# Expert blocks one iteration behind the first scores, routing of a fourth group inside iteration 0, and the last additions of four groups in one place

### What does this kernel compute?

```python
# x: [32, 256, 128]; 16 heads of 8; 8 experts, 2 of them for each token; hidden size 256; float32
xn = layernorm(x)
q, k, v = (xn @ Wq.T + bq), (xn @ Wk.T + bk), (xn @ Wv.T + bv)      # in 16 heads
attn = softmax(where(causal, q @ k.T / sqrt(8), -inf))
attention = (attn @ v) @ Wo.T + bo

probs = softmax(xn @ w_router)
top_vals, top_idx = top_k(probs, 2)
gates = top_vals / sum(top_vals)                                    # onto the two experts of a token
y = (silu(xn @ w1[e]) * (xn @ w3[e])) @ w2[e]                       # of expert e
experts = sum of gate * y over a token's two experts
shared = silu(xn @ sw1) * (xn @ sw3) @ sw2

out = x + attention + experts + shared
```

### What does the change do?

The blocks of group n are computed in iteration n+1 in place of n. Routing runs three groups ahead in place of four, so three groups are routed before the loop and the fourth, with its table, in iteration 0. The first four groups have token buffers of their own (two of them lie in tiles that are used later). The transposes of iteration 0 and the projections of its queries and keys come earlier in the prologue; the stacks' start moves from GpSimd to ScalarE and the split of the experts' weights to VectorE in iteration 0. The additions of groups 12 to 15 stand together in iteration 17, three of them with buffers of their own for the results.

```diff
-    AHEAD = 4
+    AHEAD = 3
+    RING = 4
...
+        def xn_of(r):
+            return xn[r if r in (2, 3) else r % 2]
+
+        def rows_left(engine, r):
+
+            old = r - 2 if r >= 6 else r - 4
+            engine.wait_ge(scattered[old % BATCH], 16 * CHOICES * NT * (old // BATCH + 1))
...
+        def yl_of(m):
+            return yl[:] if m <= GROUPS - BATCH else yl_last[m - (GROUPS - BATCH + 1)]
...
         def finals(n):
 
-            return [m for m in ((n - AHEAD,) if n < GROUPS else (n - AHEAD, n - AHEAD + 1) if n == GROUPS
-                                else (n - AHEAD + 1,)) if m >= 0]
+            m = n - BATCH - 1
+            return [m] if 0 <= m < GROUPS - BATCH else list(range(m, GROUPS)) if m == GROUPS - BATCH else []
...
# SyncE
-                if m > 0:
+                if m > GROUPS - BATCH:
+                    sp.wait_ge(kq_scores, BEATS * (GROUPS - 1))
+                elif m > 0:
                     sp.wait_ge(fin_done, FINAL * m)
...
+            stack(0, 0)
+            stack(0, 1)
             for e in range(E):
                 sp.dma_start(w2s[:, e], w2[e].rearrange("(a p) d -> p a d", p=P)).then_inc(d_w2, 16)
...
-            clear_rows(0)
-            load_blocks(0, 0, PER)
...
-                if p < GROUPS:
-                    load_blocks(p, 0, PER - 2)
-                    stack(p, 0)
-                    load_blocks(p, PER - 2, PER)
+                    if n == 0:
+                        stack(p, 0)
+                    load_blocks(n, 0, PER - 2)
+                    if 0 < n and p < GROUPS:
+                        stack(p, 0)
+                    load_blocks(n, PER - 2, PER)
...
-            load_results(GROUPS - 1)
-            store(GROUPS - 1)
...
# GpSimd
+            def shared_lo():
+
+                pool.wait_ge(wexp_hi, 1)
+                nc.gpsimd.tensor_tensor(w13lo[:, 6:9], raw13[2], w13hi[:, 6:9].bitcast(F32), ALU.subtract)\
+                  .then_inc(wsh_split, 1)
...
+            inverse_deviation(3)
+            x_lo(1)
+            shared_lo()
             for t in range(NT):
                 scatter(0, t)
-            token_rows(2)
-            inverse_deviation(3)
             for t in range(NT):
                 scatter(1, t)
...
-            for t in range(NT):
-                scatter(3, t)
...
# VectorE
                 dve.wait_ge(rstd_done, l + 1)
-                if l >= 2:
-                    dve.wait_ge(xT_full, l - 1)
-                    dve.wait_ge(scattered[l % 2], 16 * CHOICES * NT * (l // 2))
+                if l >= 4:
+                    dve.wait_ge(xT_full, l - 1 if l >= 6 else l - 3)
+                    rows_left(dve, l)
...
-            choose(3)
-            count_chosen(3)
-            norm_apply(4)
-            gate(3)
-            places(3)
...
-            for part in range(TABLE_PARTS):
-                table(0, part)
...
+                    if n == 0 and b in (12, 14):
+                        expert_lo(b // 2 - 6)
+                    if n == 0 and b == 15:
+                        values_start(1)
...
# TensorE
-                    if b == 1 and blocks:
-                        block_tokens(n, 0)
-                    if blocks and b in (2, 5, 8, 11, 14):
-                        block_up(n, b // 3, of)
-                    if blocks and b in (3, 6, 9, 12, 15):
-                        block_hidden(n, b // 3 - 1)
+                    if b == 1 and pairs:
+                        block_tokens(a, 0)
+                    if pairs and b in (2, 5, 8, 11, 14):
+                        block_up(a, b // 3, of)
+                    if pairs and b in (3, 6, 9, 12, 15):
+                        block_hidden(a, b // 3 - 1)
...
```

More of the change, by code:

```diff
@@ L104, in program @@
         vareps, rstd = sb("vareps", [P, NT]), sb("rstd", [P, NT])
-        xn = [sb(f"xn{i}", [P, NT, ROW]) for i in range(2)]
+        xn_own = [sb(f"xn{i}", [P, NT, ROW])[:] for i in range(2)]
         xT = [sb(f"xT{i}", [P, T]) for i in range(AHEAD + 1)]
@@ L108, in program @@
         xTlo = [sb(f"xTlo{i}", [P, T], F32R) for i in range(2)]
-        res_all = sb("res", [P, AHEAD, NT, D])
-        res = [res_all[:, i] for i in range(AHEAD)]
+        res_all = sb("res", [P, RING, NT, D])
+        res = [res_all[:, i] for i in range(RING)]
         qkhi = [sb(f"qkhi{i}", [P, T], F32R) for i in range(2)]
@@ L168, in program @@
         ones, later0, bv_rows = on[:, 0], on[:, 1], on[:, 2]
-        xin = xin_own + [hidS[0][:, i].rearrange("p (t d) -> p t d", d=D) for i in range(2)]
+        xin = xin_own + [hidS[2][:, i].rearrange("p (t d) -> p t d", d=D) for i in range(2)]
+        xn = xn_own + [own[:].rearrange("p a t -> p (a t)")[:, 0:NT * ROW].rearrange("p (t d) -> p t d", d=ROW)
+                       for own in (hidS[1], oT)]
         def xin_of(l):
             return xin[l if l in (2, 3) else l % 2]
+        def xn_of(r):
[3 more added lines that the diff above has]
+            engine.wait_ge(scattered[old % BATCH], 16 * CHOICES * NT * (old // BATCH + 1))
+        yl_last = [own[:, 2 * i:2 * i + 2].bitcast(F32).rearrange("p c (t d) -> p c t d", d=D)
+                   for own, i in ((qst[0], 0), (qst[0], 1), (kst[0], 0))]
+        def yl_of(m):
+            return yl[:] if m <= GROUPS - BATCH else yl_last[m - (GROUPS - BATCH + 1)]
         ptflat = pt[:].rearrange("p s a c -> p (s a c)")
@@ L197, in program @@
         wqk_hi, wqk_split = sem("wqk_hi"), sem("wqk_split")
-        wexp_hi, wexp_split, w2_half = sem("wexp_hi"), sem("wexp_split"), sem("w2_half")
+        wexp_hi, wexp_split, wsh_split, w2_half = sem("wexp_hi"), sem("wexp_split"), sem("wsh_split"), sem("w2_half")
         x_in = [sem(f"x_in{i}") for i in range(4)]
-        res_in = [sem(f"res_in{i}") for i in range(AHEAD)]
-        stored = [sem(f"stored{i}") for i in range(AHEAD)]
+        res_in = [sem(f"res_in{i}") for i in range(RING)]
+        stored = [sem(f"stored{i}") for i in range(RING)]
         stats_done, mv_done, var_done, rstd_done = sem("stats_done"), sem("mv_done"), sem("var_done"), sem("rstd_done")
@@ L218, in program @@
         rk_full, tabled, tok_done, cleared = sem("rk_full"), sem("tabled"), sem("tok_done"), sem("cleared")
-        scattered = [sem(f"scattered{i}") for i in range(2)]
+        scattered = [sem(f"scattered{i}") for i in range(BATCH)]
         xg_in, meta = sem("xg_in"), sem("meta")
@@ L225, in program @@
         y_sent = [sem(f"y_sent{i}") for i in range(2)]
-        y_in = sem("y_in")
+        y_in = [sem(f"y_in{i}") for i in range(RING)]
         sh_full, sh_tanh, sh_silu, sh_hid = sem("sh_full"), sem("sh_tanh"), sem("sh_silu"), sem("sh_hid")
@@ L386, in _ @@
             load_x(3)
-            for k in range(3):
+            for k in (2, 0, 1):
                 first, last = 3 * k, min(3 * k + 3, E)
@@ L397, in _ @@
             sp.dma_start(w2s[:, E], sw2.rearrange("(a p) d -> p a d", p=P)).then_inc(d_w2, 16)
-            stack(0, 0)
-            stack(0, 1)
-            clear_rows(0)
-            load_blocks(0, 0, PER)
             for n in range(GROUPS + 2):
[L403 to L406, removed]
+                a, f, p, l = n - 1, n - 2, n + 1, n + AHEAD + 1
+                if 0 < n and l < GROUPS:
                     load_x(l)
@@ L465, in residual @@
             def residual(g):
-                pool.wait_ge(res_in[g % AHEAD], 16 * (g // AHEAD + 1))
+                pool.wait_ge(res_in[g % RING], 16 * (g // RING + 1))
                 if g == 0:
                     pool.wait_ge(bias_ready, 2)
-                own = res[g % AHEAD]
+                own = res[g % RING]
                 nc.gpsimd.tensor_tensor(own, own, bo_b[:].unsqueeze(1).broadcast_to([P, NT, D]),
@@ L511, in _ @@
             inverse_deviation(0)
-            token_rows(0)
             nc.gpsimd.affine_select(out=later0, in_=later0, compare_op=ALU.is_ge, fill=MASKED, base=0,
                                     pattern=[[-1, P]], channel_multiplier=1).then_inc(c_const, 1)
-            stack_start(0)
+            for r in range(AHEAD + 1):
+                token_rows(r)
             inverse_deviation(1)
-            token_rows(1)
-            nc.gpsimd.memset(mcol[:], 0.0).then_inc(c_mcol, 1)
             nc.gpsimd.iota(iotap[:], pattern=[[0, 1]], base=0, channel_multiplier=1,
@@ L531, in _ @@
                                     channel_multiplier=0).then_inc(c_const, 1)
+            nc.gpsimd.memset(mcol[:], 0.0).then_inc(c_mcol, 1)
             inverse_deviation(2)
+            inverse_deviation(3)
+            x_lo(1)
+            shared_lo()
             for t in range(NT):
                 scatter(0, t)
[L535 to L536 removed]
             for t in range(NT):
                 scatter(1, t)
[L539 removed]
             inverse_deviation(4)
[L541 removed]
             for t in range(NT):
                 scatter(2, t)
[L544 to L552 removed]
             for n in range(GROUPS + 2):
[L554 to L555 removed]
+                a, f, p, r, l = n - 1, n - 2, n + 1, n + AHEAD, n + AHEAD + 1
```

(154 more changed lines are left out.)

92 lines of the change are left out of this document (41 added, 51 removed).

### What did one profiled run look like?

The page is one execution under the profiler, slowest core; times in us unless marked ns, Lnnn a source line. Parts: engine busy times, 40 slices in busy tenths (PEclk is TensorE's granted clock), DMA queues, the critical chain, the costliest instruction groups (busy, mean ns, idle before and its releaser), DMA issues.

```text
span 1000.0 us, 22379 instructions
## 1 busy us (share of the span) xinstructions
PE 825.3 (83%) x7800; PEld 633.0 (63%) x7800; DVE 678.6 (68%) x1975; ACT 478.2 (48%) x838; POOL 527.8 (53%) x637
## 2 busy tenths in 40 slices
PE   4112589899889999999899999999899999999883
PEld 3112466677767676767676777777676777776652
DVE  5435277767787777878687768778866667676413
ACT  1101134555555555555455555655455565555440
POOL 3455544747465656565465747575653535353520
PEclk9999999999999999999899999999999999999966
DMA  7301132323324151524333332424141505050112
GB/s 208 87 29 51 48 86 73 92 73 81 87 67 104 52 138 48 136 59 126 84 82 93 88 102 74 122 62 122 53 125 34 149 15 147 20 147 12 31 46 77
DMA packets 103819, 83.27 MB, mean 83 GB/s; under 512 B 13919, under 2 KB 86757, under 8 KB 103712
## 3 DMA queue, kind: packets, MB, share of 16 engines
q1 hardware_dynamic: 94496, 64.92, 25.5%
q0 software_dynamic: 9216, 16.94, 5.4%
HBM read 31.30 MB, written 25.33 MB: 57 GB/s over the span
## 4 chain that ended last, share of the span: by engine, by line
PE 44%; DVE 30%; issue 9%; POOL 8%; ACT 4%; DMA 3%; SPq 1%; DVEq 0%; POOLq 0%; ACTq 0%
PE A L1210 6%; PE Bk L1344 6%; PE Sc L1217 5%; DVE mx L934 5%; POOL byexp L450 5%; DVE bhid L970 4%; DVE bhid L967 4%; PE Y L1247 3%; PE M L1293 3%; PE Bk L1332 3%; DVE mx L933 3%; DVE res L995 2%; PE M L1160 2%; PE Bk L1322 2%; PE Bk L1324 2%
## 5 line engine op out<-in xcount | busy, mean ns | idle before, releaser
L476 POOL TENSOR_SCALAR_AFFINE_SELECT pt<-pt 128x512 f32<-128x512 f32 x256 | 165.0, 645 | 309.7 <-ACT pt L627 309.3
L627 ACT ACTIVATE pt<-A 128x768 f32<-128x768 f32 x256 | 208.0, 812 | 101.1 <-PE A L1210 98.2
L460 POOL DMA_INDIRECT ychoice<-ysb,yidx x160 | 158.0, 987 | 46.7 <-issue 40.6
L934 DVE TENSOR_REDUCE mx<-Sc 128x2 f32<-128x512 f32 x256 | 174.2, 680 | 0.0
L933 DVE TENSOR_REDUCE mx<-Sc 128x2 f32<-128x256 f32 x256 | 107.7, 421 | 90.7 <-PE Sc L1217 90.3
L450 POOL DMA_INDIRECT byexp<-xn,slot_u x128 | 124.9, 976 | 48.7 <-issue 32.1
L1210 PE MATMUL A<-qst,kst 32*128 32x256 f32 x1024 | 130.8, 332 | 23.4 <-DVE mx L934 16.0
L1203 PE MATMUL Sc<-kst,qst 32*128 32x256 f32 x1024 | 129.9, 331 | 6.9 <-DVE mx L934 5.1
L1217 PE MATMUL Sc<-later,ident_r 128*128 128x256 f32 x512 | 129.9, 336 | 0.0
L1210 PEld LDWEIGHTS A<-qst,kst 32*128 32x128 f32 x1024 | 79.5, 187 | 79.0 <-issue 59.4
L1217 PEld LDWEIGHTS Sc<-later,ident_r 128*128 128x128 f32 x512 | 76.9, 189 | 35.0 <-issue 1.1
(11 more groups left out here) (195 smaller groups left out, 1604.4 us busy)
## 6 DMA issues: line engine op xcount, KB each, us to landing
xgb<-byexp SPq DMA_DIRECT2D x160, 65.0 KB
qst<-qkhi SPq DMA_DIRECT2D x64, 128.0 KB
kst<-qkhi SPq DMA_DIRECT2D x64, 128.0 KB
yl<-ychoice SPq DMA_DIRECT2D x32, 256.0 KB
qst<-qklo SPq DMA_DIRECT2D x32, 128.0 KB
kst<-qklo SPq DMA_DIRECT2D x32, 128.0 KB
res<-in_L_attn_x SPq DMA_DIRECT2D x16, 256.0 KB, 2.9
out<-res SPq DMA_DIRECT2D x16, 256.0 KB, 2.3
```

The costliest lines, as they stand in the source:

```text
L460: nc.gpsimd.indirect_dma_start(out=ychoice[:], in_=ysb[k % 2][:, u, :], in_offset=None, out_offset=bass.IndirectOffsetOnAxis(ap=yidx[n % 2 ...
L476: nc.gpsimd.affine_select(out=diag, in_=diag, compare_op=ALU.is_ge, fill=0.0, base=0, pattern=[[0, 2], [0, 2], [1, P]], channel_multiplier ...
L627: nc.scalar.activation(pt[:, p % SLOTS], A[:, :, 0:3 * P], ACT.Exp, scale=SCALE).then_inc(exp_done, 1)
L934: nc.vector.reduce_max(own[:, QT * s + 1, j0:j0 + 2], Sc[:, :, 2 * P:4 * P], AX.X).then_inc(max_done, 1)
```

### How fast was the old version?

| what | before |
|---|---|
| median of 3 runs | 997.75 us |
| the profiled execution's own time | 1002.11 us |
| its span in the profile | 1000.0 us |
| TensorE matmul busy | 825.3 us (83%) |
| TensorE weight loads | 633.0 us (63%) |
| VectorE busy | 678.6 us (68%) |
| GpSimd busy | 527.8 us (53%) |
| ScalarE busy | 478.2 us (48%) |
| mean granted TensorE clock | 0.972 |

### Faster or slower?

Change in run time: -5.1%.

The kernel after the change takes 950.86 us (median of 4 runs, 946.67 to 951.14), against 998.69 us for the kernel before in the same runs; the ratio over the runs is put at 0.9489 with a 95% interval of 0.9455 to 0.9523 (that of the two medians is 0.952, inside the interval). The forecast was 950 us, with a range of 931 to 968.

A forecast was written before the change was run, and what follows sets the result against it. The prediction took the kernel's start to be bound by a chain of waits, not by an engine. Its terms summed as 997.75 - 57 + 3 + 15 - 9 = 950 us, range 931 to 968.

The forecast's parts named there:

- Iteration 0 starts near 50 us and takes 50 us, a gain of 57 us: First iteration: with no scatters or loads before its scores, it ends near 100 us instead of 157, 57 us less.
- The 3.1 us a beat: Iteration 0's pace in the kernel before, 37.5 us from beat 3 to beat 15, kept for the kernel after: 50 us.
- One more of the full iterations holds a routing, 3 us more: Loop between iteration 0 and the end: same work, but one more full iteration holds a routing, about 3 us more.
- Iteration 16 takes 15 us more with the blocks: Near the end: iteration 16 now carries five block pairs, 45 us in place of 30 of its own, 15 more.
- The 45 us that the forecast gave it with blocks: Iteration 16: five block pairs at the pace of iteration 0 take 45 us.
- the 30 us that it took as its own without them: Iteration 16 before the change: of about 41 us up to the first reload, 30 estimated as its own.
- The reloads that go away save 9 us: At the end: the serial reloads, each 3.45 us and its waits between additions, go away, about 9 us less.
- The fourth routing inside iteration 0: Iteration 0: the fourth routing is added to VectorE there, with three routings left before it; no separate size given.
- The sum: Whole kernel: 997.75 - 57 + 3 + 15 - 9 = 950 us.
- The way to end slower: Iteration 0 held by VectorE and 24 scatters' descriptors until about 140 us, end costing 30 us: about 1,010 us; slower, chance 0.03.

### Why was the prediction right?

The main cause is that iteration 0 no longer waits for scattered tokens, neither before its first score nor inside it. Before, the third, fourth and fifth normalisations each waited for the scatter that freed one of two token buffers, so the first score came at 90.6 us; and after two beats TensorE stood 11.38 us for the first blocks, which need all 32 scatters. After the change the first score comes at 40.3 us, iteration 0 takes 45.7 us in place of 66.3, and iteration 1 starts 70.9 us earlier. Runs show that both gates held: four token buffers given to the kernel before, alone, took it from 998.7 to 976.3 us, with TensorE then waiting 15.98 us for the blocks in iteration 0; and taking two of the four buffers from the kernel after put it back from 950.9 to 971.9 us, with the first score at 64.8 us. The buffers alone are worth 22.5 us, and the rest of the change without them 26.9. That rest is more than the move of the blocks, which no run tried alone.

Point by point:

- *Iteration 0 starts near 50 us and takes 50 us, a gain of 57 us.* Right in its mechanism, too small in its size. The start was at 40.3 us: with free buffers VectorE's three routings follow each other without a wait for a scatter (their choices start at 20.33, 29.96 and 35.56). The 3.1 us a beat, taken from an iteration with blocks, was 2.9 without them (45.7 us over 16 beats), although a routing, a table and two weight splits were added to VectorE. Measured by iteration 1's first score by key, the gain was 70.9 us; by the base addition of group 0, 68.7.
- *One more of the full iterations holds a routing, 3 us more.* From the base addition of group 0 to that of group 13 it was 684.7 us after and 680.6 before: 4.1 us more. One execution is a weak witness for so little: over all traces this stretch took 681.4 to 684.7 us in the three kernels with three groups routed before the loop and 675.3 to 682.5 in the four with four, with means that lie 4.1 us apart.
- *Iteration 16 takes 15 us more with the blocks.* It took 8.0 us more (45.5 in place of 37.6 from one base addition to the next). The 45 us that the forecast gave it with blocks were right; the 30 us that it took as its own without them were too few. A likely reason, TensorE's clock, stands below.
- *The reloads that go away save 9 us.* The reloads cost what was said: with one result buffer in the kernel after, the end after the last base addition was 24.2 us in place of 11.9, 12.3 us more. But as a gain over the kernel before the term was wrong. That kernel had a single reload behind its last base addition (12.3 us to the end, against 11.9 after); its other additions lay between its last two base additions, 19.5 us apart, and these are 21.3 us apart after. So the buffers pay for putting four additions at the end, and as a gain over the kernel before they leave little. In sum the end cost 9.5 us where the forecast had 6.
- *The fourth routing inside iteration 0.* It was a part of the expected early start, and a small one: with four groups routed before the loop the kernel took 955.1 us, 4.2 more (not clear of the noise), once the fifth group's inverse deviation didn't stand behind sixteen scatters; with it there, 962.2 us.
- *The sum.* The terms of the traces are -68.7 + 4.1 + 9.5 = -55.1 us, the difference of the two spans; the forecast had -48 us, and the medians differ by 47.8. The match to one microsecond is partly chance: the profiled execution before took 1002.11 us, above its median, and that after 946.67, the fastest of its runs. The start was undersized by some 12 us, the end and the loop by 5, and the rest of the difference is the spread between executions.
- *The way to end slower*, that iteration 0 is held until 140 us by VectorE and by GpSimd's scatters, did not come about. GpSimd issued the last scatter of the first four groups at 70.6 us and then stood idle for 16 us.

A likely reason why the blocks made iteration 16 only 8.0 us longer is TensorE's clock, in these rows (stretch, busy us of TensorE, its weight loads, VectorE, ScalarE and GpSimd with their counts, granted clock, DMA share, GB/s), the kernel before first:

```profile
930.00:968.00 38.00, 33.32 (x285) 22.70 (x276) 10.73 (x28) 17.86 (x28) 15.31 (x21) 0.73 0.10 30
```

```profile
866.00:911.00 45.00, 37.78 (x355) 27.69 (x354) 18.66 (x44) 23.85 (x42) 21.18 (x27) 1.00 0.14 42
```

Before, the iteration ran in part at the lower level: four matmuls of the scores by key took 0.50 us up to 945.6 us and 0.79 from 949.5 on. After, they took 0.50 us throughout, and 70 more matmuls in the trace cost only 4.5 us of busy time. TensorE's idle time was not smaller after (7.2 us in 45, against 4.7 in 38). That the blocks kept the clock up was not tried by a run.

What stays open: with four token buffers alone the kernel took 976.3 us, and with late blocks, a new order before the loop and a joint end besides, four groups still routed before the loop, 955.1. This step of 21.2 us holds the blocks' move, the earlier projections, the moved start of the stacks and the moved weight splits together, and they were not tried apart. The two traces divide it in time only: the first score came 12.7 us earlier (48.0 in place of 60.7), before any block is used, and iteration 0 was 23.6 us shorter (50.7 in place of 74.3, by the first score by key at 98.7 and at 135.0); the rest of the kernel then gave some of it back.

### What carries over to other kernels?

A prologue that hands out work through few buffers can hide a second gate behind the first: look for what the first iteration would wait for next, and price the removal of one wait by the landing of the next. Here four token buffers alone moved the first score by 29.9 us, to 60.7, but the blocks, there at 88.9 in place of 110.3, by only 21.4, and the kernel gained 22.5. Work that hangs on a long chain of transfers was well put one iteration behind the first work that doesn't: it made a late iteration 8.0 us longer and the whole end 9.5, against some 69 us at the start. In a queue that works in order, a 1 us instruction that another engine waits for belongs ahead of a run of scatters, not behind it: here that place was worth 7 us.

### What did the runs show of the hardware?

VectorE's work was stretched by GpSimd's. In the kernel after, while GpSimd's subtraction on the weights ran, two small VectorE comparisons took together as long as that subtraction (start, duration, engine, line):

```profile
22.68 3.50 DVE L829 TENSOR_TENSOR hot<-iota,topf 128x32 f32<-128x32 f32 x2
22.69 3.44 POOL L502 TENSOR_TENSOR w13lo<-res,w13hi 128x1536 fp32r<-128x1536 f32 x1
```

The first of the two took 0.18 us; the second began at 22.78, behind the start of GpSimd's subtraction, and took 3.40. The same pair takes 0.29 us at 31.27, when GpSimd is issuing scatters. The Trainium skill, "SBUF — State Buffer", section "Who interferes with whom", says that a VectorE instruction with two SBUF inputs contends with a GpSimd instruction that reads SBUF, and, of VectorE's two-port modes, that whoever issues first holds the shared ports for the whole instruction while the other blocks. The trace agrees for these two-input comparisons: the second one, issued behind GpSimd's 3.44 us, ended with it, and about 3.2 us of the first routing are lost on it.

An indirect scatter of 128 rows keeps GpSimd 0.96 us, with 0.30 us before the next: 10.1 us for the eight of a group, which is what each buffer wait of the kernel before was made of, besides 2.3 to 2.6 us of landing.

The clock row of a profile is not always a witness for the first iteration. Over the same 25 us of iteration 0, the kernel after and a variant of it that differs only in the loads of the last results show (stretch, busy us of TensorE, its weight loads, VectorE, ScalarE and GpSimd with their counts, granted clock, DMA share, GB/s), the kernel after first:

```profile
50.00:75.00 25.00, 20.92 (x84) 15.33 (x84) 19.00 (x57) 3.04 (x6) 16.93 (x19) 1.00 0.25 74
```

```profile
50.00:75.00 25.00, 20.92 (x84) 15.30 (x84) 18.82 (x57) 3.04 (x6) 16.98 (x19) 0.50 0.26 74
```

TensorE's matmuls are busy 20.92 us in both, at 0.50 (the level of 1.2 GHz) in one and at 1.00 in the other. The single instructions are the surer sign. A 128x256 matmul of the shared part, from the kernel after (it takes the same in the variant, at 47.22) and, last, from a later stretch of the kernel before (clock row 0.99):

```profile
47.21 0.41 PE L1138 MATMUL M<-xThi,w13hi 128*128 128x256 f32 x1
```

```profile
151.43 0.28 PE L1113 MATMUL M<-xThi,w13hi 128*128 128x256 f32 x1
```

It takes 0.41 us in both executions, with the next start 0.21 us later, and 0.28 at the upper level, with the next start 0.12 us later. So iteration 0 ran at the lower level in both executions. In the kernel before it did so too (0.41 us at 112.20), so the two iterations 0 are compared at the same level.
